# The first three tiles' stages of a fused attention and mixture-of-experts block put into a new order

## The chip, the cores and the metric

One NeuronCore of a Trainium2 chip runs the whole program. The metric is the time of one execution on the device in microseconds (us); less is better. The engines are TensorE (PE; its weight loads are PEld), VectorE (DVE), ScalarE (ACT), GpSimd (POOL) and SyncE (SP, which here only issues DMAs). Each runs its own instruction stream in order, and they wait for one another on semaphores.

## What is computed

Input x is [2, 1024, 128]: two batches b of 1024 rows. Everything is float32 at the borders.

```python
mod = (silu(c) @ wmod).reshape(2, 6, 1, 128)          # sa, ca, ga, sb, cb, gb; |ga|, |gb| >= 0.25
h = layernorm(x) * (1 + ca) + sa
q = rope(h @ Wq), k = rope(h @ Wk), v = h @ Wv        # 16 heads of 64; one k and one v for all heads
out = softmax(causal(q k^T / 8)) v                    # per head
x = x + ga * (out @ Wo)
h = layernorm(x) * (1 + cb) + sb
comb = top-2 of 8 softmax router weights of h @ gate.T
x = x + gb * sum_e comb[:, e] * (h @ expert_w[e].T + expert_b[e])
```

## The kernel before

**Tiles and parts.** The rows are cut into 8 tiles t of 128 rows (both batches together). A part p = 2t + b is one tile of one batch, and a group G = 2p + g is the half of a part's 16 heads with g = 0 or 1. Tile 0 is G 0 to 3, tile 1 is G 4 to 7, tile 2 is G 8 to 11; G 12 is the first of tile 3. Group G of tile t has t + 1 blocks of keys, so it has t + 1 units (G, i), where a unit is the scores of 8 heads against one block of 128 keys.

**Stages.** Work is cut into named stages, tuples such as ("unit", 4, 1). For each engine the builder walks one list, ORDER, and emits that engine's share of each stage, so ORDER fixes the order within every engine, the DMA queue of SP too. What stage does what:

- stats1, norm1, norm1T, tab, q0, q, kv: statistics of a tile (DVE, then four small POOL instructions), the normalisation (ACT), its transpose (PE) with the copy out to h1T (ACT), the transposed rotation tables (PE, copied by ACT), and the projections (PE).
- rope (t, b): DVE multiplies the projected q by the tables (L997, L1004, into q_cos and q_sin), POOL adds the two (L1249), and then SP issues 8 DMAs (feed, L406) that bring the rows to their places in qT. Tile 0 takes another way, q0, with no DMA. kv has the products on DVE (L976, L978), the sum on POOL (L1239) and a rounded copy on ACT (L825).
- cast (p): ACT copies qT to q_r (L836; for tile 0 L829) for the cheaper pass of scores that only looks for maxima. It waits for the feed's DMAs.
- max (p, m): PE computes scores for one job of pairs of heads (L542, L550 for the mask), DVE takes their maxima (L914, L911). mT (p): PE transposes the maxima (L640) and DVE spreads them to shift (L1014).
- unit (G, i): PE puts the shift and the scores into one buffer (L491, L496), ACT takes the exponential into P (L781), POOL masks the block on the diagonal (L1188) and adds up the blocks (L1195, L1198). pv (G): products with v (PE L518), copied by ACT to o_raw (L843).
- sums, rT, wo: the softmax denominators (PE L650, DVE L1023), their spreading (PE L672, DVE L1031 to oT), and the output projection (PE L691, DVE L1041 adds it to x_sb). scale_wo and scale_we (POOL L1206, L1216) fold the gates into weights.
- stats2, norm2, norm2T, router, top, combT, bias, expert, mix: the second half, the mixture of experts.

**Buffers.** All of TensorE's results go through four accumulation buffers X0 to X3, handed out in rotation over the stages of ORDER that fill one. ledger() works this out from ORDER, and TensorE's stage waits in take() until the stage that had this buffer last has been read by its reader. With another order each stage stands behind another predecessor.

**What else sets the order.** P has 10 slots; the exponential of unit u waits for the product and the sum of unit u - 10. Slots 6 to 9 hold raw weights at the start, so the exponential of the ninth unit (6, 0) waits for wo_scaled and that of the tenth (6, 1) for we_scaled. On ScalarE the cast of a part stands in ORDER among exponentials and copies, and all that is behind it waits with it.

**The list itself.** early_order() holds the stages of tile 0 and a few of tile 1, written out by hand; program_order() takes it and then places the stages of groups 4 to 31 by rules: each has a group, and within it goes among the units, sorted by rank() ahead of pv, or after it.

Of the kernel before, what the change touches and what calls it, by code (L numbers as in the profile page):

```python
# [9 lines left out]
EXPERTS, TOPK = 8, 2  # L10
# [20 lines left out]
def key_blocks(G):  # L31

    j = tile_of(G)
    return [j] + list(range(j))
# [41 lines left out]
def max_jobs(p):  # L76

    width = (p // 2 + 1) * T
    jobs = []
    if width > BANK:  # L80
        jobs += [(0, BANK, i, i + 1) for i in range(PAIRS)]
    c0 = 0 if width <= BANK else BANK
    n = BANK // (width - c0)
    return jobs + [(c0, width, i, min(i + n, PAIRS)) for i in range(0, PAIRS, n)]
# [15 lines left out]
            "top": 5, "bias": 5, "expert": 6, "mix": 6, "q": 8, "mod": 8, "rope": 8, "max": 9}[name]  # L100


def early_order():


    order = [("silu",), ("stats1", 0), ("mod", 0), ("stats1", 1), ("back",), ("norm1", 0), ("norm1T", 0), ("tab", 0),
             ("q0", 0), ("norm1", 1), ("q0", 1), ("kv", 0), ("cast0", 0), ("q0", 2), ("max", 0, 0), ("norm1T", 1),
             ("tab", 1), ("turn",), ("mT", 0, 0, 1), ("q0", 3), ("unit", 0, 0), ("cast0", 1), ("kv", 1), ("q", 1, 0),
             ("rope", 1, 0), ("max", 0, 1), ("cast", 1), ("mT", 0, 1, 2), ("max", 1, 0), ("max", 1, 1), ("unit", 1, 0),
             ("pv", 0), ("q", 1, 1), ("mT", 1, 0, 2), ("mod", 1), ("unit", 2, 0), ("pv", 1), ("unit", 3, 0), ("stats1", 2),  # L110
             ("norm1", 2), ("gates",), ("rope", 1, 1), ("pv", 2), ("sums", 0, 0, 2), ("norm1T", 2), ("tab", 2), ("cast", 2),
             ("scale_wo", 0), ("pv", 3), ("rT", 0, 0, 2), ("kv", 2)]
    order += [("max", 2, m) for m in range(len(max_jobs(2)))]
    return order + [("mT", 2, 0, 2), ("cast", 3), ("scale_wo", 1), ("wo", 0)]


def program_order():

    order = early_order()
    during = {G: [] for G in range(GROUPS)}  # L120
    between = {G: [] for G in range(GROUPS)}
    before = {G: [] for G in range(GROUPS)}
    after = {G: [] for G in range(GROUPS)}

    def at(where, G, *stage):
        where[G].append(stage)


    for p in range(1, PARTS - 1):
        at(before, 2 * p + 2, "sums", p, 0, 2)  # L130
        at(after, 2 * p + 2, "rT", p, 0, 2)
        at(before, 2 * p + 3, "wo", p)

    for p in range(3, PARTS):
        jobs = [("max", p, m) for m in range(len(max_jobs(p)))]
        where = [4] if p == 3 else [6, 7] if p == 4 else [2 * p - 3, 2 * p - 2]
        for n, G in enumerate(where):
            mine = jobs[len(jobs) * n // len(where):len(jobs) * (n + 1) // len(where)]
            most = len(key_blocks(G))
            during[G] += mine[:most]  # L140
            before[G] += mine[most:]
        at(after, where[-1], "mT", p, 0, 2)
    at(after, 4, "scale_we", 0)
    at(after, 5, "scale_we", 1)
    for t in range(2, TILES):
        if t > 2:
            at(before, max(4 * t - 10, 4), "stats1", t)
            if t > 3:
                at(between, 4 * t - 9, "norm1", t)
                at(before, 4 * t - 9, "norm1T", t)  # L150
            else:
                at(after, 4, "norm1", t)
                at(after, 4, "norm1T", t)
            at(after, 4 * t - 8, "tab", t)
            at(before, 4 * t - 7, "kv", t)
        G0, G1 = max(4 * t - 6, 4), max(4 * t - 4, 5)
        at(before, G0, "q", t, 0)
        at(before, G0, "rope", t, 0)
        at(after, max(4 * t - 5, 5), "cast", 2 * t)
        at(before, G1, "q", t, 1)  # L160
        at(before, G1, "rope", t, 1)
        at(after, max(4 * t - 3, 6), "cast", 2 * t + 1)
    for t in range(TILES - 1):
        at(before, 4 * t + 5, "stats2", t)
        if t < TILES - 2:
            at(between, 4 * t + 6, "norm2", t)
            at(before, 4 * t + 6, "norm2T", t)
            at(before, 4 * t + 7, "router", t)
            for k in range(TOPS):
                at(between, 4 * t + 8, "top", t, k)  # L170
            at(before, 4 * t + 8, "combT", t)
            at(after, 4 * t + 8, "bias", t)
            at(before, 4 * t + 9, "expert", t, 0)
            at(before, 4 * t + 9, "mix", t, 0, 0, EXPERTS)
            at(before, 4 * t + 10, "expert", t, 1)
            at(before, 4 * t + 10, "mix", t, 1, 0, EXPERTS)
    t = TILES - 2
    at(after, 29, "norm2", t)
    at(after, 29, "norm2T", t)
    at(before, 30, "router", t)  # L180
    for k in range(TOPS):
        at(before, 30, "top", t, k)
    at(after, 30, "combT", t)
    at(before, 31, "stats2", 7)
    at(before, 31, "bias", t)
    at(before, 31, "expert", t, 0)
    at(before, 31, "mix", t, 0, 0, EXPERTS)
    at(after, 30, "sums", 15, 0, 1)
    for G in range(4, GROUPS):
        n, jobs, small = len(key_blocks(G)), during[G], between[G]  # L190
        gaps = max(n - 1, 1)
        for i in range(n):
            order.append(("unit", G, i))
            order += jobs[len(jobs) * i // n:len(jobs) * (i + 1) // n]
            if (G, i) == (GROUPS - 1, 3):
                order.append(("rT", 15, 0, 1))
            if i < gaps:
                order += small[len(small) * i // gaps:len(small) * (i + 1) // gaps]
        order += sorted(before[G], key=rank) + [("pv", G)] + after[G]
    order += [("norm2", 7), ("sums", 15, 1, 2), ("pv_more", 31, 1), ("norm2T", 7), ("rT", 15, 1, 2), ("pv_more", 31, 2),  # L200
              ("router", 7)]
    order += [("top", 7, k) for k in range(TOPS)]
    order += [("pv_more", 31, 3), ("wo", 15), ("combT", 7), ("take", 15), ("wo_more", 15), ("stats2", 8), ("bias", 7),
              ("expert", 6, 1), ("mix", 6, 1, 0, EXPERTS), ("norm2", 8), ("expert", 7, 0), ("norm2T", 8),
              ("mix", 7, 0, 0, 4), ("router", 8), ("expert", 7, 1)]
    order += [("top", 8, k) for k in range(4)]
    for k in range(4):
        order += [("mix", 7, 0, 4 + k, 5 + k), ("top", 8, 4 + k)]
    return order + [("combT", 8), ("bias", 8), ("mix", 7, 1, 0, EXPERTS)]

# [7 lines left out]

TOPS = 8
ORDER = program_order()


# [1090 lines left out]
```

## Time and profile before

| | |
|---|---|
| median of 3 runs | 568.58 us (568.48 to 568.94) |
| the profiled execution | 568.94 us, its span 567.1 us |
| busy in the span: PE / DVE / ACT / POOL | 530.8 / 364.6 / 225.5 / 365.9 us |
| mean granted TensorE clock | 0.981 |

The span goes from the first to the last instruction; 1.84 us of the profiled execution lie outside it. Busy time of an engine counts its instructions' own time. The granted clock is that of TensorE as a share of 2.4 GHz; 0.50 is its lower level, 1.2 GHz. Idle time of an engine off the critical chain costs nothing.

### The profile page before, as it was taken

To read this page: it belongs to the slowest core of one execution; us is meant where nothing else is said; L and a number is where in the kernel's file an instruction comes from. 1 tells how busy PE (TensorE), PEld (TensorE's weight loads), DVE (VectorE), ACT (ScalarE), POOL (GpSimd) and SP (SyncE) were. 2 spreads that over 40 slices of the span, in tenths; PEclk is the share of its full clock that TensorE was granted. 3 is DMA by queue.
4 is the path that set the end of the run, shared out by engine and by line. 5 is a ranking of instruction groups with operands and counts; after the bars stand their busy time and mean duration, and the time that the engine had idled before them with its cause. 6 is when DMAs were issued, how large, how long until landed. Compare 5 with 4: busy or idle time off the path is not lost.

```text
span 567.1 us, 10059 instructions
## 1 busy us (share of the span) xinstructions
PE 530.8 (94%) x3941; PEld 302.3 (53%) x3941; DVE 364.6 (64%) x650; ACT 225.5 (40%) x331; POOL 365.9 (65%) x266
## 2 busy tenths in 40 slices
PE   5887798989999999999999999999999999989995
PEld 4653665646555565555556545545544544434642
DVE  2543575777867877676768667756855855419456
ACT  3322334433444344543245424442543552562511
POOL 2522568646657767667877679679787877865511
PEclk9977899999999999999999999999999999999998
DMA  7510202202010201010010100100100000000000
GB/s 178 145 37 1 57 11 62 62 1 57 8 41 0 57 7 42 2 38 6 6 38 1 37 6 2 43 0 1 38 6 7 0 1 1 2 5 1 6 5 14
DMA packets 26382, 14.64 MB, mean 26 GB/s; under 512 B 16345, under 2 KB 22241, under 8 KB 26337
## 3 DMA queue, kind: packets, MB, share of 16 engines
q1 hardware_dynamic: 25232, 13.85, 10.2%
q8 instruction: 31, 0.51, 0.4%
q10 hardware_dynamic: 1104, 0.17, 0.2%
q14 instruction: 15, 0.11, 0.1%
HBM read 5.61 MB, written 1.05 MB: 12 GB/s over the span
## 4 chain that ended last, share of the span: by engine, by line
PE 82%; DVE 9%; issue 3%; ACT 2%; POOL 2%; DMA 0%; SPq 0%; DVEq 0%; POOLq 0%; ACTq 0%
PE X L518 21%; PE X L496 20%; PE X L491 7%; PE X L542 7%; PE X L691 6%; PE X L737 4%; PE X L629 4%; PE X L672 3%; DVE max_neg L914 3%; PE X L650 2%; PE X L550 2%; DVE oT L1031 1%; PE X L618 1%; PE X L598 1%; ACT P L781 1%
## 5 line engine op out<-in xcount | busy, mean ns | idle before, releaser
L1198 POOL TENSOR_TENSOR P_sum<-P_sum,P 128x1024 f32<-128x1024 f32 x74 | 176.2, 2382 | 10.6
L781 ACT ACTIVATE P<-X 128x1024 f32<-128x1024 f32 x144 | 147.0, 1023 | 79.0 <-PE X L496 74.7
L911 DVE TENSOR_REDUCE max_part<-X 128x2 f32<-128x1024 f32 (+3 forms) x108 | 126.6, 1184 | 50.7 <-PE X L550 31.2
L496 PE MATMUL X<-qT,kT 64*128 64x512 f32 x576 | 149.7, 594 | 0.0
L518 PE MATMUL X<-P,v_sb 128*64 128x512 f32 x560 | 127.0, 598 | 0.0
L542 PE MATMUL X<-k_r,q_r 64*128 64x512 f32 (+3 forms) x384 | 112.9, 599 | 2.2 <-ACT q_r L829 1.9
L1188 POOL TENSOR_SCALAR_AFFINE_SELECT P<-P 128x1024 f32<-128x1024 f32 x28 | 30.7, 1096 | 96.1 <-ACT P L781 96.1
L843 ACT COPY o_raw<-X 128x512 f32<-128x512 f32 x32 | 18.8, 588 | 156.6 <-PE X L518 156.6
L491 PE MATMUL X<-shift,ones_r 64*128 64x512 f32 x288 | 74.2, 502 | 3.9 <-DVE shift L1014 2.1
L518 PEld LDWEIGHTS X<-P,v_sb 128*64 128x64 f32 x560 | 37.4, 136 | 68.7 <-issue 67.2
L1195 POOL TENSOR_TENSOR P_sum<-P 128x1024 f32<-128x1024 f32 x28 | 66.2, 2365 | 10.8 <-ACT P L781 9.6
L496 PEld LDWEIGHTS X<-qT,kT 64*128 64x128 f32 x576 | 57.0, 188 | 11.3 <-issue 4.1
L914 DVE TENSOR_REDUCE max_neg<-X 128x2 f32<-128x768 f32 (+3 forms) x44 | 48.5, 1124 | 16.4 <-PE X L550 16.4
L542 PEld LDWEIGHTS X<-k_r,q_r 64*128 64x128 f32 x384 | 37.6, 190 | 38.6 <-issue 29.2
L1031 DVE TENSOR_TENSOR oT<-o_raw,X 128x512 f32<-128x512 f32 x32 | 20.6, 683 | 41.3 <-PE X L672 41.3
L491 PEld LDWEIGHTS X<-shift,ones_r 64*128 64x128 f32 x288 | 28.8, 187 | 32.6 <-issue 15.7
L1249 POOL TENSOR_TENSOR q_cos<-q_cos,q_sin 128x1024 f32<-128x1024 f32 x14 | 33.0, 2355 | 8.8 <-DVE q_sin L1004 8.7
L691 PEld LDWEIGHTS X<-wo_g,oT 128*128 128x128 f32 x256 | 31.4, 200 | 9.0 <-ACT P L781 4.5
L691 PE MATMUL X<-wo_g,oT 128*128 128x128 f32 x256 | 34.5, 290 | 1.0 <-DVE oT L1031 1.0
L550 PE MATMUL X<-mask_half,ident_half 64*128 64x128 bf16 (+1 forms) x512 | 33.8, 212 | 0.0
L737 PE MATMUL X<-we_g,h2T 128*128 128x512 f32 x64 | 30.5, 602 | 0.0
L550 PEld LDWEIGHTS X<-mask_half,ident_half 64*128 64x128 bf16 x512 | 15.3, 97 | 27.2 <-issue 24.9
(119 smaller groups left out, 564.5 us busy)
## 6 DMA issues: line engine op xcount, KB each, us to landing
qT<-q_cos SPq DMA_DIRECT2D x112, 64.0 KB, 2.0
rows<-sin_k_dram SPq DMA_DIRECT2D x24, 64.0 KB, 2.3
out_dram<-out_sb SPq DMA_DIRECT2D x16, 64.0 KB, 1.6
x_sb<-x_dram SPq DMA_DIRECT2D x2, 384.0 KB, 5.0
rows<-cos_k_dram SPq DMA_DIRECT2D x8, 64.0 KB, 2.4
P<-wq_dram SPq DMA_DIRECT2D x2, 256.0 KB, 3.7
P<-wo_dram SPq DMA_DIRECT2D x1, 512.0 KB, 7.2
P<-expert_w_dram SPq DMA_DIRECT2D x1, 512.0 KB, 7.9
```

The lines of the kernel that those rows point to most:

```text
L491: nc.tensor.matmul(to[:, e * BANK:(e + 1) * BANK], ones_r[rows, :], shift[rows, p % 2, 4 * g:4 * g + 4, :].rearrange("p n t -> p (n t)"), ...
L496: last = nc.tensor.matmul(to[:, e * BANK:(e + 1) * BANK], kT[rows, b, kb * T:(kb + 1) * T], qT[rows, j % 2, b, :, 2 * g:2 * g + 2, :], sta ...
L518: last = nc.tensor.matmul(to[e * DH:(e + 1) * DH, 0:BANK], v_sb[:, b, kb, :], source[:, e * BANK:(e + 1) * BANK], start=(at == 0), stop=(a ...
L542: last = nc.tensor.matmul(to[:, at:at + width], q_r[rows, p % 2, i // 2 % 2, 2 * (i // 4) + i % 2, :], k_r[rows, b, c0:c1], start=True, st ...
L550: last = nc.tensor.matmul(to[:, at - T + half * DH:at], ident_half[rows, half, :], mask_half[rows, half, half * DH:T], start=False, stop=( ...
L691: last = nc.tensor.matmul(to[:, 0:DIM], oT[:, p % 2, n, :], wo_g[:, b, pair, :], start=(n == 0), stop=(n == PAIRS - 1))
L737: nc.tensor.matmul(to[:, half * BANK:(half + 1) * BANK], h2T[:, t % 2, b, :], we_g[:, b, 4 * half:4 * half + 4, :].rearrange("p e d -> p ( ...
L781: nc.scalar.activation(P[u % RING][:], X[AT["unit", G, i][0]][:], ACT.Exp, scale=SCALE).then_inc(probs, 1)
L911: nc.vector.tensor_reduce(max_part[:, int(c0 > 0), :, i0:i1], chunks, AX.X, ALU.max)\
L914: nc.vector.tensor_reduce(max_neg[:, p % 2, :, i0:i1], chunks, AX.X, ALU.max, negate=True)\
L1195: nc.gpsimd.tensor_tensor(total, P[(u - 1) % RING][:], P[u % RING][:], ALU.add).then_inc(summed, 1)
L1198: nc.gpsimd.tensor_tensor(total, total, P[u % RING][:], ALU.add).then_inc(summed, 1)
```

## The change

early_order() goes away. In its place stands a list EARLY of 186 stages, from the first one to pv 11, which is the end of tile 2. program_order() builds the rest by its rules as before, leaves out what is in EARLY, and puts it behind. EARLY holds exactly the stages that stood ahead of ("cast", 8) and ("unit", 12, 0) before, so from there on the list is the same one. No instruction is added or taken away, no operand's size changes, and the buffers X are handed out by the same rule. Within the stretch the stages of TensorE, DVE, ACT, POOL and SP stand in another order, and with that the stages that follow each other in a buffer.

```diff
@@ -100,23 +100,40 @@
             "top": 5, "bias": 5, "expert": 6, "mix": 6, "q": 8, "mod": 8, "rope": 8, "max": 9}[name]
 
 
-def early_order():
-
-
-    order = [("silu",), ("stats1", 0), ("mod", 0), ("stats1", 1), ("back",), ("norm1", 0), ("norm1T", 0), ("tab", 0),
-             ("q0", 0), ("norm1", 1), ("q0", 1), ("kv", 0), ("cast0", 0), ("q0", 2), ("max", 0, 0), ("norm1T", 1),
-             ("tab", 1), ("turn",), ("mT", 0, 0, 1), ("q0", 3), ("unit", 0, 0), ("cast0", 1), ("kv", 1), ("q", 1, 0),
-             ("rope", 1, 0), ("max", 0, 1), ("cast", 1), ("mT", 0, 1, 2), ("max", 1, 0), ("max", 1, 1), ("unit", 1, 0),
-             ("pv", 0), ("q", 1, 1), ("mT", 1, 0, 2), ("mod", 1), ("unit", 2, 0), ("pv", 1), ("unit", 3, 0), ("stats1", 2),
-             ("norm1", 2), ("gates",), ("rope", 1, 1), ("pv", 2), ("sums", 0, 0, 2), ("norm1T", 2), ("tab", 2), ("cast", 2),
-             ("scale_wo", 0), ("pv", 3), ("rT", 0, 0, 2), ("kv", 2)]
-    order += [("max", 2, m) for m in range(len(max_jobs(2)))]
-    return order + [("mT", 2, 0, 2), ("cast", 3), ("scale_wo", 1), ("wo", 0)]
+
+
+EARLY = [
+    ("stats1", 0), ("silu",), ("mod", 0), ("norm1", 0), ("back",), ("norm1T", 0), ("tab", 0), ("stats1", 1), ("q0", 0),
+    ("kv", 0), ("norm1", 1), ("q0", 1), ("q0", 2), ("cast0", 0), ("q0", 3), ("turn",), ("max", 0, 0), ("tab", 1),
+    ("norm1T", 1), ("mT", 0, 0, 1), ("mod", 1), ("cast0", 1), ("cast", 1), ("stats1", 2), ("unit", 0, 0), ("max", 0, 1),
+    ("q", 1, 0), ("rope", 1, 0), ("kv", 1), ("mT", 0, 1, 2), ("max", 1, 0), ("max", 1, 1), ("unit", 1, 0), ("pv", 0),
+    ("mT", 1, 0, 2), ("tab", 2), ("gates",), ("norm1", 2), ("stats1", 3), ("unit", 2, 0), ("cast", 2), ("unit", 3, 0),
+    ("norm1T", 2), ("q", 1, 1), ("pv", 1), ("pv", 2), ("rope", 1, 1), ("scale_wo", 0), ("sums", 0, 0, 2), ("max", 2, 0),
+    ("max", 2, 1), ("rT", 0, 0, 2), ("max", 2, 2), ("max", 2, 3), ("pv", 3), ("sums", 1, 0, 2), ("cast", 3),
+    ("scale_wo", 1), ("kv", 2), ("mT", 2, 0, 2), ("wo", 0), ("tab", 3), ("unit", 4, 0), ("stats1", 4), ("max", 3, 0),
+    ("unit", 4, 1), ("max", 3, 1), ("q", 2, 0), ("pv", 4), ("rope", 2, 0), ("norm1", 3), ("max", 3, 2), ("scale_we", 0),
+    ("unit", 5, 0), ("rT", 1, 0, 2), ("unit", 5, 1), ("max", 3, 3), ("norm1T", 3), ("wo", 1), ("stats2", 0), ("kv", 3),
+    ("mT", 3, 0, 2), ("scale_we", 1), ("q", 2, 1), ("pv", 5), ("rope", 2, 1), ("sums", 2, 0, 2), ("cast", 4),
+    ("unit", 6, 0), ("unit", 6, 1), ("norm2", 0), ("max", 4, 0), ("max", 4, 1), ("q", 3, 0), ("norm2T", 0), ("norm1", 4),
+    ("rope", 3, 0), ("unit", 7, 0), ("unit", 7, 1), ("max", 4, 2), ("rT", 2, 0, 2), ("max", 4, 3), ("cast", 5),
+    ("max", 4, 4), ("pv", 6), ("router", 0), ("max", 5, 0), ("max", 5, 1), ("max", 4, 5), ("max", 4, 6), ("wo", 2),
+    ("top", 0, 0), ("max", 4, 7), ("norm1T", 4), ("max", 5, 2), ("max", 5, 3), ("mT", 4, 0, 2), ("pv", 7), ("max", 5, 4),
+    ("max", 5, 5), ("cast", 6), ("top", 0, 1), ("unit", 8, 0), ("top", 0, 2), ("top", 0, 3), ("unit", 8, 1),
+    ("top", 0, 4), ("top", 0, 5), ("unit", 8, 2), ("max", 5, 6), ("q", 3, 1), ("top", 0, 6), ("top", 0, 7),
+    ("rope", 3, 1), ("sums", 3, 0, 2), ("combT", 0), ("pv", 8), ("bias", 0), ("max", 5, 7), ("unit", 9, 0),
+    ("rT", 3, 0, 2), ("unit", 9, 1), ("max", 6, 0), ("max", 6, 1), ("unit", 9, 2), ("max", 6, 2), ("wo", 3),
+    ("mT", 5, 0, 2), ("expert", 0, 0), ("unit", 10, 0), ("cast", 7), ("stats2", 1), ("mix", 0, 0, 0, 8), ("max", 6, 3),
+    ("unit", 10, 1), ("max", 6, 4), ("unit", 10, 2), ("max", 6, 5), ("max", 6, 6), ("pv", 9), ("sums", 4, 0, 2),
+    ("tab", 4), ("stats1", 5), ("expert", 0, 1), ("norm2", 1), ("mix", 0, 1, 0, 8), ("norm2T", 1), ("kv", 4),
+    ("rT", 4, 0, 2), ("max", 6, 7), ("q", 4, 0), ("norm1", 5), ("unit", 11, 0), ("rope", 4, 0), ("max", 7, 0),
+    ("unit", 11, 1), ("unit", 11, 2), ("max", 7, 1), ("max", 7, 2), ("wo", 4), ("norm1T", 5), ("mT", 6, 0, 2),
+    ("router", 1), ("max", 7, 3), ("pv", 10), ("pv", 11),
+]
 
 
 def program_order():
 
-    order = early_order()
+    order = []
     during = {G: [] for G in range(GROUPS)}
     between = {G: [] for G in range(GROUPS)}
     before = {G: [] for G in range(GROUPS)}
@@ -206,7 +223,9 @@
     order += [("top", 8, k) for k in range(4)]
     for k in range(4):
         order += [("mix", 7, 0, 4 + k, 5 + k), ("top", 8, 4 + k)]
-    return order + [("combT", 8), ("bias", 8), ("mix", 7, 1, 0, EXPERTS)]
+    order += [("combT", 8), ("bias", 8), ("mix", 7, 1, 0, EXPERTS)]
+    early = set(EARLY)
+    return EARLY + [stage for stage in order if stage not in early]
```

## Rows read from the trace of the kernel before

**Rows 1.** The page: span, TensorE's busy share and clock in 40 slices of 14.2 us.
```profile
span 567.1 us, 10059 instructions
...
PE   5887798989999999999999999999999999989995
...
PEclk9977899999999999999999999999999999999998
```

**Rows 2.** Busy time of TensorE by stretches: from:to, length, busy (instructions), clock.
```profile
0.00:7.74 7.74, 0.99 (x5) 1.00 0.71 164
7.74:168.67 160.93, 143.23 (x1186) 0.95 0.21 50
168.67:540.00 371.33, 367.39 (x2649) 1.00 0.06 13
540.00:567.10 27.10, 19.20 (x108) 0.91 0.03 10
```

**Rows 3.** Waits of TensorE, 0 to 200 us: total, times, longest.
```profile
PE X L640 <- DVE max_neg L914: 6.6, 4, 3.0
...
PE X L518 <- DVE q_sin L1004: 3.0, 1, 3.0
PE X L491 <- DVE shift L1014: 2.1, 2, 1.5
PE X L542 <- ACT q_r L829: 1.9, 1, 1.9
PE X L629 <- ACT P L781: 1.6, 1, 1.6
```

**Rows 4.** Busy time of TensorE in the stretches at the lower clock.
```profile
33.30:40.10 6.80, 6.80 (x50) 0.50 0.33 77
47.80:53.60 5.80, 5.60 (x16) 0.50 0.01 3
67.40:70.80 3.40, 3.38 (x16) 0.50 0.08 12
```

**Rows 5.** The same, a light stretch and the later part of the stretch.
```profile
17.69:31.50 13.81, 9.78 (x94) 1.00 0.31 71
...
77.56:168.67 91.11, 86.03 (x729) 1.00 0.16 37
```

**Rows 6.** Timeline of TensorE: start, length, what [idle before it, and releaser].
```profile
26.77 2.00 PE L629 MATMUL X<-h1T,wq_sb 128*128 128x128 f32 x16
28.71 0.33 PE L542 MATMUL X<-k_r,q_r 64*128 64x128 f32 x2
...
32.46 0.33 PE L640 MATMUL X<-ident_sb,max_neg 128*128 128x128 f32 x1 [2.59 <-DVE max_neg L914]
...
168.67 0.50 PE L491 MATMUL X<-shift,ones_r 64*128 64x512 f32 x2
```

**Rows 7.** Timeline of DVE around the first rope stage.
```profile
28.91 1.22 DVE L997 TENSOR_TENSOR q_cos<-X,table 128x1024 f32<-128x1024 f32 x1 [1.05 <-PE X L629]
30.06 1.21 DVE L1004 TENSOR_TENSOR q_sin<-X,table 128x1024 f32<-128x1024 f32 x1
31.19 1.22 DVE L914 TENSOR_REDUCE max_neg<-X 128x8 f32<-128x1024 f32 x1
```

**Rows 8.** Timeline of GpSimd: the sum of rope (1, 1).
```profile
56.16 2.35 POOL L1249 TENSOR_TENSOR q_cos<-q_cos,q_sin 128x1024 f32<-128x1024 f32 x1
```

**Rows 9.** Busy time of GpSimd by stretches.
```profile
7.74:168.67 160.93, 85.67 (x73) 0.95 0.21 50
168.67:540.00 371.33, 272.47 (x160) 1.00 0.06 13
```

**Rows 10.** Timeline of ScalarE: the cast behind that rope's feed.
```profile
65.73 1.05 ACT L836 CAST q_r<-qT 128x1024 fp32r<-128x1024 f32 x1 [1.65 <-DMA qT<-q_cos]
```

**Rows 11.** Timeline of SP: the eight DMAs of one feed.
```profile
82.65 4.95 SPq L406 DMA_DIRECT2D qT<-q_cos  x8
```

**Rows 12.** The page's group of exponentials: count, busy, mean ns, idle before.
```profile
L781 ACT ACTIVATE P<-X 128x1024 f32<-128x1024 f32 x144 | 147.0, 1023 | 79.0 <-PE X L496 74.7
```

## The prediction

> **What bounds the kernel now.** I read the page first: how busy TensorE is in each slice. It stands at 9 tenths from about 140 us to the end of the 38th slice, and at 5 to 9 tenths before that, and its clock dips only in the first six slices and at the very end [rows 1]. Then I asked for the stretches. The stages that the change permutes end where TensorE starts unit (12, 0), at 168.67 us [rows 6]. From there to 540 us TensorE is busy 367.39 of 371.33 us, so it alone sets that part's length, and an order of other stages can't do much there. Between 7.74 us (its first transpose of normalised rows) and 168.67 us it is busy 143.23 of 160.93 us, so 17.70 us are idle [rows 2]. The first 7.74 us wait for loads and the first statistics, which the change can't hurry: the list's first stages hang on the same transfers.
>
> The waits name the idle time [rows 3]. On the maxima: 6.6 us in four waits, of which 2.59 us [rows 6] and 2.99 us (the longest) are the large ones. On the rotation of part 3: 2.97 us. Then 1.88 us for the first cast, 1.65 us for an exponential, 1.53 us (of 2.1 in two) for a shift. These six are 13.61 us; the other 4.09 us are a dozen waits of 0.2 to 1.0 us. Last I asked for the clock. After the three longest waits TensorE runs at the lower level for 6.80, 5.60 and 3.38 us of busy time, 15.78 us in all [rows 4]. The same matmuls at the upper level take half of that, so the lower clock costs another 7.89 us. Thus at most 17.70 + 7.89 = 25.59 us lie in this stretch.
>
> **The change, part by part.** No instruction comes or goes, so TensorE's own work stays: 143.23 - 7.89 = 135.3 us at the upper clock. What changes is who is behind whom. I walked the new list stage by stage for each engine, with durations from rows: a q projection holds TensorE for 28.71 - 26.77 = 1.94 us [rows 6], a rope stage holds DVE for 31.19 - 28.91 = 2.28 us and a maximum of 1024 columns 1.23 us [rows 7], an exponential 1.02 us [rows 12], a sum of rope on GpSimd 2.35 us [rows 8]. Where two engines meet I let the later one win. For each of the six large waits:
>
> First cast (1.88 us). Before, TensorE goes from q0 2 straight to max (0, 0) and waits for the cast. Now kv 0 comes one projection earlier and q0 3 stands between. Its 1.7 us are useful work; max (0, 0) starts at about 19.6 us, as before, with one projection more done. All 1.88 us go, but for some 0.1.
>
> Maxima of part 0 (2.59 us). Before, DVE does rope (1, 0), 2.28 us, ahead of the maximum of (0, 1), and the transpose mT waits. Now max (0, 1) is ahead of q (1, 0) on both engines, so DVE takes the maximum while TensorE projects, and mT (0, 1, 2) stands behind kv 1 as well. The rope is later relative to the maxima, but its sum on GpSimd ends at about 32.3 us in my walk, no later than now.
>
> Rotation of part 3 (2.97 us). Before, pv 1 takes the buffer of q (1, 1), whose reader on DVE stands behind the gates' small chain and stats1 2. Now both of these come some 15 us earlier, and the buffer of q (1, 1) passes to max (2, 0) only after pv 1, pv 2 and sums 0: about 3.0 us of TensorE work over 2.28 us of rope.
>
> Maxima of part 2 (2.99 us). Before, four maxima in a row, 1.23 us each on DVE for 0.6 each on TensorE, then mT 2. Now pv 3, sums 1 and kv 2 (about 3.3 us) stand between max (2, 3) and mT 2. In the walk DVE is done at 50.05 us and TensorE reaches mT 2 at 50.25: covered, by little. If the cover fails, it costs at most what lags, some 0.5 us for each DVE instruction more in front.
>
> Exponential (1.65 us). Before, (6, 1) waits for the second scaling of the expert weights on GpSimd. In the walk that scaling ends at about 74.6 us, and the scores of (6, 1) at 76.8.
>
> Shift of part 4 (1.53 us). Now pv 7, max (5, 4) and max (5, 5), 2.6 us, lie between mT 4 and unit (8, 0), and DVE has two maxima and the shift ahead of it, about 3 us. I count it as gone, with a doubt.
>
> What the new order adds. The wait for mT (0, 0, 1) comes earlier in the list's work: TensorE has tab 1 and norm1T 1 to do while DVE takes the maximum; the walk leaves 0.7 us. Another 0.3 us is left ahead of unit (1, 0). One wait is put into a queue: cast 2 on ScalarE waits for the feed of part 2, and behind it stand the exponential of (3, 0) and the copy of norm1T 2, which pv 2 and sums 0 need. A feed took 4.95 us for SP to issue [rows 11], and from the end of the sum on GpSimd to the cast 65.73 - 58.51 = 7.2 us [rows 8, 10]. With the sum done at 32.3 us the cast starts at 39.5, the exponential ends at 41.5, and TensorE would come to pv 2 at 41.3: about nothing, but with no slack. The later casts have 1 to 5 us of slack in the walk. The queue of SP holds six feeds and two sets of table rows in the stretch, with gaps of more than 7 us between sums: no queueing. The first statistics now go ahead of silu on DVE, which puts mod 0 off by some 0.5 us, under the wait for the normalised rows that follows it before 7.74 us anyway: nothing. GpSimd has 85.67 us of work in the stretch [rows 9]; in about 140 us that is 61%, so it keeps up. DVE's four maxima in a row now overlap products; its total is unchanged.
>
> The sum: 13.61 (six waits) + 7.89 (clock, since no gap of the walk is above 1 us) - 1.0 (new waits), the small 4.09 us left as they are: 20.5 us gained. The walk itself, whose steps are rounded, puts unit (12, 0) at 148 to 149 us instead of 168.67, which agrees. The profiled execution took 568.94 us with a span of 567.1 and 1.84 around it; 568.94 - 20.5 = 548.4, and as it stands 0.06% above the median of 568.58, I say **548.1 us**.
>
> Bounds. Above: the small waits go too, 24.6 us. Below: half of the six waits come back in other places, 13.61 / 2 = 6.8, which leaves 13.7. I take 20.5, nearer the top, because the later part of the old order shows what well interleaved stages do here: 86.03 busy of 91.11 us at clock 1.00 from 77.56 us on [rows 5]; and that is before its own 1.65 and 1.53 are mended.
>
> **The rivals.** Micro-gaps hold the clock down (chance 10%). The new order still cycles four buffers with some twenty short stops. If TensorE falls to its lower level as often as before without a long wait ahead of it, the 7.89 us stay: 20.5 - 7.9 = 12.6, 556.0 us. The rows speak against it: from 17.69 to 31.50 us TensorE is busy only 9.78 of 13.81 us and keeps the upper level [rows 5], and all three falls come right after a wait of 2.6 us or more. The Trainium skill, in TensorE: Matmul & The Clock Gate, under the failure mode of cycling through the accumulation queue, says that short stops between groups of matmuls are enough to make the clock swing between its levels; by that rule the gain would be the 12.6 us. The stretch just named does not bear it out here, so I leave it at this chance.
>
> Waits return elsewhere (18%). The handovers that the walk covers by 0.2 to 0.5 us (mT 2, pv 2, unit (8, 0)) slip, and push a wait above 2.5 us that takes the clock along. Half of the six waits and one fall of 3.4 us: gain 20.5 - 6.8 - 3.4 = 10.3, 558.3 us at the far end, 552 with a third of it.
>
> Given back later (3%): behind unit (12, 0) another engine sets the pace, and the lead melts to nothing; 568.6 us. GpSimd would be the one, 272.47 of 371.33 us [rows 9]; at 73% it has room, and TensorE's idle time there is 3.94 us, so I see no place for it.
>
> Slower (4%): the casts behind the feeds. Six feeds fall in the stretch, each with a cast in front of exponentials on ScalarE, and by the walk their slacks are about 0, 1, 2.6, 2, 3 and 4.6 us, 13.2 in all. The gain is used up when six times the lateness less 13.2 reaches 20.5, at 5.6 us of lateness each, that is feeds of 12.8 us in place of 7.2. At 14 us each it would be 6 x 6.8 - 13.2 - 20.5 = 7.1 us slower, 575.7 us, and the clock would fall too. Against it: a feed in the trace spends 4.95 of its 7.2 us in issuing, which the change doesn't touch.
>
> **How the numbers follow.** My forecast, gains of 17 to 24.6 us, has 62%; the small waits going further still 3%; micro-gaps 10%, returning waits 18%, given back 3%, slower 4%. The range from 544.5 to 556.5 us takes the forecast, the micro-gaps and most of the returning waits, and leaves some 2 in 10 out. A measurement of this kernel can tell 0.2%, 1.1 us, from no change. Faster by more than that: 62 + 3 + 10 + 18 = 93%; within: 3%; slower: 4%.
>
> **What would show it.** Right: TensorE starts unit (12, 0) at 147 to 151 us; its clock is 1.00 in all of 20 to 80 us; no wait of TensorE above 1.2 us after 8 us; the waits on max_neg of 2.59 and 2.99 us and on q_sin are gone; behind unit (12, 0) the trace is the old one, shifted. Wrong: a slice at clock 0.5 to 0.9 in the first 80 us (micro-gaps or returned waits); a wait of the exponential of (3, 0) or of q_r on the feed's DMA of several us; new waits on P_sum or masked blocks, which would make GpSimd late; or a start of unit (12, 0) as forecast with an end that isn't, which would make the lead worthless.

## The result, and the profile after

The new order takes 544.52 us (median of 4 runs, 543.0 to 546.29) against 568.76 us beside it, a ratio of 0.9573 with a 95% interval of 0.9551 to 0.9594. I had said 548.1 us and a range from 544.5 to 556.5. The direction and most of the mechanism held, but the gain is larger than forecast: by the ratio, 0.9573 x 568.58 = 544.3 us, just under the range, and the plain median lies on its edge. So the number was too cautious, and the question is where the nearly 4 us beyond it come from.

The page of the new kernel, span and slices, answers to [rows 1]:

```profile
span 543.7 us, 10059 instructions
...
PE   5998999999999999999999999999999999989994
...
PEclk9998999999999999999999999999999999999999
```

TensorE is now at 9 tenths from the second slice on, but for the fourth and for the end, and the clock dips in that fourth slice alone. The stretches that answer to [rows 2] (from:to, length, busy, clock):

```profile
7.65:145.37 137.72, 134.33 (x1186) 0.99 0.25 59
145.37:516.60 371.23, 367.28 (x2647) 1.00 0.06 13
516.60:543.70 27.10, 19.23 (x108) 0.95 0.03 10
```

Unit (12, 0) starts at 145.37 us instead of 168.67 [rows 6]. What is behind it has kept its length, 371.23 for 371.33 us and the same last 27.1 us: the lead of 23.3 us is the whole difference of the spans, 567.1 - 543.7 = 23.4. Nothing is given back. The waits of TensorE up to 200 us, which answer to [rows 3]:

```profile
PE X L581 <- DVE silu L954: 5.3, 1, 5.3
PE X L537 <- ACT P L800: 1.8, 1, 1.8
PE X L600 <- ACT normed L804: 1.3, 1, 1.3
PE X L659 <- DVE max_neg L933: 0.8, 2, 0.6
PE X L510 <- ACT P L800: 0.3, 1, 0.3
PE X L510 <- DVE shift L1033: 0.2, 1, 0.2
PE X L669 <- DVE oT L1050: 0.2, 1, 0.2
```

The first and the third row end by 7.65 us, ahead of the stretch. In it the six long ones are gone, and most of the small ones. One new wait stands out, ahead of pv 2. TensorE, then ScalarE, around it, and TensorE's clock behind it:

```profile
39.70 1.08 PE L537 MATMUL X<-P_sum,v_sb 128*64 128x512 f32 x4
42.57 1.91 PE L537 MATMUL X<-P_sum,v_sb 128*64 128x512 f32 x4 [1.79 <-ACT P L800]
```

```profile
36.58 1.02 ACT L800 ACTIVATE P<-X 128x1024 f32<-128x1024 f32 x1
40.55 1.05 ACT L855 CAST q_r<-qT 128x1024 fp32r<-128x1024 f32 x1 [2.94 <-DMA qT<-q_cos]
41.50 1.02 ACT L800 ACTIVATE P<-X 128x1024 f32<-128x1024 f32 x1
```

```profile
42.60:46.00 3.40, 3.40 (x36) 0.51 0.00 0
```

ScalarE has (2, 0)'s exponential done at 37.60 us, then waits 2.94 us at cast 2 for the feed, with (3, 0)'s exponential behind it. TensorE waits 1.79 us, and in this execution its clock goes to the lower level for 3.40 us right after, which costs 1.7 us.

### The profile page after: what moved, and what is told of

It is laid out like the page before. It is cut to its first block, busy times and chain, and to the rows that moved or that the text cites. A ratio compares the mean times of both kernels' runs of the same rounds, so it can differ in the third digit from the quotient of the medians.

```text
span 543.7 us, 10059 instructions
## 1 busy us (share of the span) xinstructions
PE 521.9 (96%) x3941; PEld 298.2 (55%) x3941; DVE 363.8 (67%) x650; ACT 225.2 (41%) x331; POOL 365.4 (67%) x266
## 3 DMA queue, kind: packets, MB, share of 16 engines
HBM read 5.61 MB, written 1.05 MB: 12 GB/s over the span
## 4 chain that ended last, share of the span: by engine, by line
PE 86%; DVE 6%; issue 2%; ACT 2%; DMA 1%; SPq 1%; POOL 1%; POOLq 0%; DVEq 0%; ACTq 0%
PE X L537 22%; PE X L515 21%; PE X L510 8%; PE X L561 7%; PE X L710 5%; PE X L756 5%; PE X L648 4%; PE X L669 3%; PE X L691 3%; PE X L569 2%; PE X L637 2%; DVE max_neg L933 2%; PE X L617 1%; DVE oT L1050 1%; DMA qT<-q_cos 1%
## 5 line engine op out<-in xcount | busy, mean ns | idle before, releaser
L930 DVE TENSOR_REDUCE max_part<-X 128x2 f32<-128x1024 f32 (+3 forms) x108 | 126.6, 1183 | 50.7 <-PE X L569 31.2
L515 PE MATMUL X<-qT,kT 64*128 64x512 f32 x576 | 147.9, 588 | 0.0
L561 PE MATMUL X<-k_r,q_r 64*128 64x512 f32 (+3 forms) x384 | 110.5, 589 | 0.1
L710 PEld LDWEIGHTS X<-wo_g,oT 128*128 128x128 f32 x256 | 29.9, 191 | 8.4 <-ACT P L800 4.5
L710 PE MATMUL X<-wo_g,oT 128*128 128x128 f32 x256 | 32.9, 281 | 1.0 <-DVE oT L1050 1.0
L569 PEld LDWEIGHTS X<-mask_half,ident_half 64*128 64x128 bf16 x512 | 14.9, 95 | 26.2 <-issue 23.3
```

The lines of the kernel that those rows point to most:

```text
L515: last = nc.tensor.matmul(to[:, e * BANK:(e + 1) * BANK], kT[rows, b, kb * T:(kb + 1) * T], qT[rows, j % 2, b, :, 2 * g:2 * g + 2, :], sta ...
L561: last = nc.tensor.matmul(to[:, at:at + width], q_r[rows, p % 2, i // 2 % 2, 2 * (i // 4) + i % 2, :], k_r[rows, b, c0:c1], start=True, st ...
L569: last = nc.tensor.matmul(to[:, at - T + half * DH:at], ident_half[rows, half, :], mask_half[rows, half, half * DH:T], start=False, stop=( ...
L710: last = nc.tensor.matmul(to[:, 0:DIM], oT[:, p % 2, n, :], wo_g[:, b, pair, :], start=(n == 0), stop=(n == PAIRS - 1))
L930: nc.vector.tensor_reduce(max_part[:, int(c0 > 0), :, i0:i1], chunks, AX.X, ALU.max)\
```

## The experiments

**The cast behind the exponential.** In the new list cast 2 is moved by two places:

```diff
-    ("unit", 2, 0), ("cast", 2), ("unit", 3, 0), ("norm1T", 2), ("q", 1, 1), ...
+    ("unit", 2, 0), ("unit", 3, 0), ("norm1T", 2), ("cast", 2), ("q", 1, 1), ...
```

> The new order, with the cast of part 2 moved on ScalarE from ahead of the exponential of (3, 0) to behind the copy of norm1T 2. Theory (the cast waits 2.94 us for the feed's DMAs and holds the exponential, so TensorE waits 1.79 us ahead of pv 2 and its clock falls right after it in some executions): that wait goes, the clock stays at the upper level in every execution, so the spread of the runs shrinks and the time is 1.8 us below the undisturbed runs of the new order (543.0 to 543.5) and 3.5 to 4.5 below the others: 540.5 to 542 us. Rival (pv 2 would wait anyway, for the mask on GpSimd or its buffer, and the fall of the clock has nothing to do with the wait): 543 to 546 us with the same spread.

Measured: 542.52 us (median of five executions, 541.48 to 544.57), ratio 0.954 (0.9517 to 0.9563), span of the profiled execution 539.6. A sixth execution took 1049.54 us at a granted clock of 1.0. It isn't among the five, there is no trace of it, and its cause is open. ScalarE of this kernel:

```profile
36.11 2.11 ACT L800 ACTIVATE P<-X 128x1024 f32<-128x1024 f32 x2
38.12 0.80 ACT L832 ACTIVATE h1T<-X,mod_cols 128x128 f32<-128x128 f32 x2
40.05 1.05 ACT L855 CAST q_r<-qT 128x1024 fp32r<-128x1024 f32 x1 [1.12 <-DMA qT<-q_cos]
```

TensorE's stretches up to unit (4, 0) and from there to unit (12, 0):

```profile
7.60:51.66 44.06, 42.67 (x411) 1.00 0.43 107
51.66:141.30 89.64, 89.48 (x779) 1.00 0.17 38
```

The wait at pv 2 is gone, and unit (12, 0) starts 4.1 us earlier in the profiled execution. The three executions with a mean clock of 0.997 or 0.998 took 541.5 to 542.5 us, close to the theory's 540.5 to 542. But two more, at 0.994, took 544.2 and 544.6: the spread did not shrink, and the theory's claim that the clock would stay up in every execution failed. So the wait was real, and it was not the only place where the clock falls. Because of that scatter the interval of the ratio overlaps with the new order's own (0.9542 to 0.9572, below), and what shows the gain is the two traces.

**The new order once more.**

> The new order once more, beside the others. Theory of two kinds of execution: times fall in two groups, some 543.0 to 543.5 us with a mean clock of 0.996 and some 545.5 to 546.3 us with 0.992 to 0.994, the second being those in which the clock falls after the wait at pv 2. Rival: a continuous scatter that doesn't go with the clock.

Measured: 544.34 us (543.55 to 545.91), ratio 0.9557 (0.9542 to 0.9572). Runs with a clock of 0.996 took 543.55 to 544.4 us, those with 0.993 and 0.994 545.91 and 544.34: the time goes with the clock, though not in two clean groups. The profile of this run shows another place. TensorE's clock in two stretches, then its longest wait there:

```profile
23.95:27.25 3.30, 3.30 (x30) 0.50 0.19 32
42.00:45.00 3.00, 1.60 (x8) 1.00 0.39 69
```

```profile
22.34 0.33 PE L659 MATMUL X<-ident_sb,max_neg 128*128 128x128 f32 x1 [0.62 <-DVE max_neg L933]
22.51 0.96 PE L581 MATMUL X<-silu,wmod_sb 128*128 128x2 f32 x8
```

Here the clock fell at 23.9 us, behind a wait of only 0.62 us and a group of matmuls of two columns, and did not fall behind the wait at pv 2 (1.4 us in this execution). In the first profile it was the other way round.

**The first part alone, and the second alone.** EARLY up to unit (4, 0) with the former order behind it, and the former order up to there with the rest of EARLY behind it:

```diff
+    early = EARLY[:EARLY.index(("unit", 4, 0))]
+    return early + [stage for stage in order if stage not in set(early)]
```

```diff
+    first = order[:order.index(("unit", 4, 0))]
+    then = first + [stage for stage in EARLY if stage not in set(first)]
+    return then + [stage for stage in order if stage not in set(then)]
```

> The new order up to unit (4, 0), which is 43 buffer fills, and from there the former order. TensorE starts unit (4, 0) at 55.77 us in the new trace and at 71.06 in the old one. Theory (each part's gain is its own): 15.3 us of the gain are here, 553 to 554 us. Rival (the lead of the first part is given back, since the former order of tiles 1 and 2 was laid out for later feeds and runs into waits on casts or GpSimd): 556 us or more. Second rival (the lead also mends the waits of the former order's second part): 549 or less.

> The former order up to unit (4, 0), and from there the new one to the end of tile 2. Between unit (4, 0) and unit (12, 0) the new trace takes 89.60 us and the old one 97.61. Theory: 8.0 us of the gain are here, 560 to 561.5 us. Rival (the new second part needs what the first part did early, such as stats1 3, sums 1 and tab 3, and waits for it): less than 5 us of gain.

Measured: 549.54 us, ratio 0.965 (0.9632 to 0.9669), and 562.04 us, ratio 0.9877 (0.9856 to 0.9898). Unit (4, 0) in the two profiles:

```profile
53.44 0.50 PE L529 MATMUL X<-shift,ones_r 64*128 64x512 f32 x2
```

```profile
72.40 0.50 PE L530 MATMUL X<-shift,ones_r 64*128 64x512 f32 x2
```

The spans are 547.6 and 560.3 us, 19.5 and 6.8 us below the old one. The first part gives more than the 15.3 I expected, for two reasons. In its execution the clock stays up and the wait at pv 2 is 1.4 instead of 1.79 us, so unit (4, 0) comes 2.3 us earlier than in the new kernel's profile, 17.6 us before the old one; and the new first part holds sums 1 and tab 3 (1.6 us of TensorE's time), which the old one did later. That is 19.2 of 19.5. The second part, less these 1.6 of its apparent 8.0, should give 6.4: it gives 6.8. Neither part needs the other. By the medians the two gains, 19.4 and 6.9 us, add up to 26.3, 1.7 more than the 24.6 of the new order beside them. The executions of the first part alone all have a mean clock of 0.996 to 0.998, those of the new order 0.993 to 0.996. Why the clock fares better there is open.

**The clock apart from the waits.** In the kernel before, matmuls are put into the two long waits for maxima:

```diff
                 elif name == "mT":
+                    to, filled = take(stage)
+                    if stage in (("mT", 0, 1, 2), ("mT", 2, 0, 2)):
+                        for _n in range(9):
+                            nc.tensor.transpose(to[:, BANK:BANK + T], ident_sb[:], ident_sb[:])
                     ...
-                    to, filled = take(stage)
```

> The kernel before, with nine transposes of the identity (0.22 us each, 2.0 us in all) issued by TensorE into an unused part of its buffer ahead of its two long waits for maxima, mT (0, 1, 2) and mT (2, 0, 2). The waits end when they ended; only their emptiness goes. Theory (an empty wait of 2.6 us or more is what takes the clock down): the falls at 33.3 and 67.4 us go, (6.80 + 3.38) / 2 = 5.1 us are gained, 563.5 to 564.5 us, and the fall after pv 1's wait at 45 to 48 us stays. Rival (the clock falls from the low work of the stage as a whole): no gain or up to 2 us lost, 569 to 571 us.

Measured: 565.93 us, ratio 0.9933 (0.9904 to 0.9961), 3.8 us gained by the ratio, of 5.1 expected. TensorE's timeline around the two waits, then its clock by stretches:

```profile
29.89 1.20 PE L637 MATMUL X<-ident_sb 128*128 128x128 f32 x9
32.55 0.33 PE L643 MATMUL X<-ident_sb,max_neg 128*128 128x128 f32 x1 [1.46 <-DVE max_neg L917]
...
61.20 1.20 PE L637 MATMUL X<-ident_sb 128*128 128x128 f32 x9
64.26 0.47 PE L643 MATMUL X<-ident_sb,max_neg 128*128 128x128 f32 x1 [1.85 <-DVE max_neg L917]
64.52 3.40 PE L694 MATMUL X<-wo_g,oT 128*128 128x128 f32 x16
```

```profile
34.00:37.00 3.00, 3.00 (x34) 1.00 0.30 70
...
46.00:48.00 2.00, 2.00 (x6) 0.50 0.00 0
...
64.00:67.00 3.00, 2.74 (x13) 0.52 0.16 26
```

The nine transposes take 1.20 us and not the 2.0 that I had counted on, so each wait is filled by less than half: 1.46 of 2.59 us and 1.85 of 2.99 are left. The first fall of [rows 4] is gone, the one behind pv 1 stays. The third stays too: mT (2, 0, 2) and all that is behind it come some 3.2 us earlier, 64.26 instead of 67.42 us, and the fall with them. The spans differ by 3.3 us (567.1 and 563.8), close to the 3.4 us of the first fall. So the theory came true at one wait of two. With no wait ended earlier, 1.20 us of matmuls inside a wait kept the clock up behind it at 33 us, and the same 1.20 us did not at 64 us. In one of the five executions, 563.33 us at a mean clock of 0.991 where the others have 0.985 to 0.987, more of the lower clock went. What decides between the two is not shown.

**One stage moved.** In the kernel before:

```diff
-             ("q", 1, 0), ("rope", 1, 0), ("max", 0, 1), ("cast", 1), ...
+             ("max", 0, 1), ("q", 1, 0), ("rope", 1, 0), ("cast", 1), ...
```

> The kernel before with one stage moved: max (0, 1) ahead of q (1, 0) and rope (1, 0). Theory: the 2.59 us wait goes and with it the fall of the clock over 6.80 us, 3.4 us; the rope's sum ends 1 us later but its feed isn't on the path there: 6 us gained, 562.5 to 564 us. Rival (max (0, 1) now waits for its own cast and for q0 3's reader, and the wait only moves): under 3 us gained, 566 us or more.

Measured: 564.66 us, ratio 0.9921 (0.9895 to 0.9947), 4.5 us gained by the ratio and 5.0 by the medians, of 6 expected. In its timeline of TensorE the transpose of the maxima waits for nothing, the next unit waits a little, and pv 1's wait is where it was:

```profile
30.43 0.27 PE L640 MATMUL X<-ident_sb,max_neg 128*128 128x128 f32 x1
...
33.73 0.50 PE L491 MATMUL X<-shift,ones_r 64*128 64x512 f32 x2 [0.98 <-DVE shift L1014]
...
43.84 1.98 PE L518 MATMUL X<-P_sum,v_sb 128*64 128x512 f32 x4 [2.97 <-DVE q_sin L1004]
```

2.59 of wait and 3.4 of clock, less the new 0.98, would be 5.0. The mechanism is shown, and what the forecast for this run lacked is the new wait.

**TensorE's own work.** The two profiles differ in one more thing that no wait explains: busy time at the upper clock (next section). The new order has 18 places up to unit (12, 0) at which a stage whose matmuls use 64 rows of weights (unit, max, rT) is followed by one with all 128; the old has 26. The first question is whether the work differs at all. The kernel with only the first part new answers it: from unit (4, 0) to unit (12, 0) it runs the former order, and the new kernel and the one with only the second part new run the same stages in the new one, all at the upper clock. In the order former, new, new:

```profile
53.44:149.22 95.78, 91.00 (x778) 1.00 0.16 36
```

```profile
55.77:145.37 89.60, 89.44 (x777) 1.00 0.17 38
```

```profile
72.40:162.02 89.62, 89.47 (x778) 1.00 0.17 38
```

The same work is 1.5 us shorter in the new order, which has 13 of the places there for 18. Small matmuls ahead of every unit test the cause, in the new order:

```diff
                 to, _ = take(("unit", G, i))
+                nc.tensor.matmul(to[:, 0:2], ident_sb[:], ident_sb[:, 0:2], start=True, stop=True)
```

```diff
                 to, _ = take(("unit", G, i))
+                for e in range(2):
+                    rows = slice(e * DH, (e + 1) * DH)
+                    nc.tensor.matmul(to[:, e * BANK:e * BANK + 2], ident_sb[rows, :], ident_sb[rows, 0:2], start=True, stop=True)
```

> The new order, with one more matmul ahead of the matmuls of each of the 144 units: two columns of output, weights of all 128 rows, into the unit's own buffer, overwritten at once. 117 of the units follow a stage whose matmuls use 64 rows (unit, max, rT). Theory (two stages of 64-row matmuls overlap at their border, since the halves of the rows run side by side, and a stage over all 128 rows between them ends that): each costs its own 0.2 us and 0.25 us of lost overlap at the 117 places: 144 x 0.2 + 117 x 0.25 = 58 us, 603 us. Rival (only its own time counts): the same as the next run or less, since that one issues twice as many matmuls.

> The control: at the same 144 places two such matmuls, one with weights of rows 0 to 63, one of rows 64 to 127. They can run beside each other and beside their neighbours. Theory: their own 0.2 us each at most, 144 x 0.2 = 29 us, 573 us or less, some 25 us or more below the run with all 128 rows. Rival: equal to or above it.

Measured: 604.97 us (ratio 1.0613, 1.0575 to 1.0651) with one matmul over all rows, 573.77 us (1.008, 1.0058 to 1.0102) with two over half of them. The second is 29.4 us above the new order's 544.34, 0.20 us for each of 144 places. The first issues half as many matmuls and costs 31.2 us more: 31.2 / 117 = 0.27 us for each place where it parts two stages of 64 rows. That is the price of the border, for the places that these runs part: all 117 lie ahead of a unit, 88 behind a max, 26 behind a unit and 3 behind an rT.

**Fewer borders.** On top of the kernel with cast 2 moved, two more moves in the rules for groups 4 to 31, which now take effect behind unit (12, 0), and both together. There the borders go from 44 to 34, 31 and 21.

```diff
-        order += sorted(before[G], key=rank) + [("pv", G)] + after[G]
+        order += sorted(before[G], key=rank) + [("pv", G)] + sorted(after[G], key=lambda stage: stage[0] == "rT")
```

```diff
-            "top": 5, ..., "rope": 8, "max": 9}[name]
+            "top": 5, ..., "rope": 8, "max": -1}[name]
```

> The new order with the cast of part 2 moved, once more, as the base of the three beside it. 541.5 to 544.5 us, the lower end where the mean clock is 0.997.

> That base, with rT (64 rows) put last among the stages behind pv in groups 12 to 31, so that it stands next to the first unit of the next group. 10 fewer places behind unit (12, 0) where a stage of 64-row matmuls is followed by one over 128 rows. Theory (each such place costs 0.27 us, from the two runs with small matmuls put between): 2.7 us below the base, 539 to 541 us. Rival (rT later makes oT late for wo, or DVE reads shift and oT in a bad order): at the base or above it.

> That base, with the max jobs that are left over behind the units put first instead of last among the stages ahead of pv. 13 fewer such places. Theory: 3.5 us below the base, 538 to 540 us. Rival (several maxima in a row make TensorE wait for DVE, 1.2 us each against 0.5 us on TensorE, as at the 2.99 us wait of the kernel before): at the base or above it.

> That base with both moves, 23 fewer such places. Theory: 23 x 0.27 = 6.2 us below the base, 535.5 to 538 us, which would beat all kernels so far by more than 1%. Rival: as in the two above, at the base or above it.

Measured: 542.21 us for the base (ratio 0.9538, 0.9515 to 0.9561), 539.97 with rT moved (0.9481, 0.9459 to 0.9503), 542.67 with the maxima moved (0.953, 0.9507 to 0.9553), 540.93 with both (0.9512, 0.9495 to 0.9529). The clock of the first 30 us differs from execution to execution, so I compare the stretch behind unit (12, 0) up to the last 27.1 us; the fences are in the order base, rT, maxima, both:

```profile
141.46:512.70 371.24, 367.29 (x2647) 1.00 0.06 13
```

```profile
144.12:512.30 368.18, 364.74 (x2648) 1.00 0.06 14
```

```profile
143.88:514.60 370.72, 365.52 (x2648) 1.00 0.06 14
```

```profile
143.72:511.40 367.68, 363.00 (x2649) 1.00 0.06 14
```

With rT moved the stretch is 3.06 us shorter and busy time 2.55 less, for 10 borders: the price of 0.27 holds. With the maxima moved busy time falls by 1.77 for 13 borders, half the price, and idle time rises from 3.95 to 5.20 us: of the 3.5 us expected 0.5 are left, and by the medians nothing (542.67 against 542.21), as the rival had it. Both together give 3.56 of 6.2, so that forecast, 535.5 to 538 us, missed too. The two moves make different neighbours: rT moved puts 10 more rT ahead of a unit, a kind of place that the small matmuls had priced; the maxima moved puts 13 more max stages behind another max, which they had not. So 0.27 is not the price of every border. That the maxima's are worth half is measured, why is not. The version with rT moved has the lowest median of all kernels run here and beats both the kernel before (568.92 us beside it) and the new order; over its own base it leads by 2.2 us by the medians, and the two intervals just don't meet.

## Why the prediction was right in direction and too small

By terms, for the stretch from the first transpose of rows to unit (12, 0), 160.93 us before and 137.72 after, a gain of 23.21 us:

| term | forecast | measured |
|---|---|---|
| six long waits | 13.61 gone | gone |
| small waits, 4.09 us | stay | 1.60 of idle time left beside the new wait |
| new waits | 1.0 (0.7 + 0.3) | 1.79 at pv 2 (0.62 and 0.24 are in the row above) |
| idle time in sum | 12.6 less | 17.70 - 3.39 = 14.31 less |
| lower clock | 7.89 less | 7.89 - 1.70 = 6.19 less |
| TensorE's own work | the same | 135.34 - 132.63 = 2.71 less |

Idle time fell by 1.7 us more than forecast and the clock gave 1.7 us less, so these two together give 20.5 us both as forecast and as measured. The last row is nearly the whole miss of the profiled execution, 548.4 forecast for it and 545.58 measured. The median, 544.52, lies another 1.1 us lower, since this execution is one of those in which the clock falls.

**The step that failed is that TensorE's own work stays.** I took 143.23 - 7.89 = 135.3 us as fixed, because no instruction comes or goes. But stages of 64-row matmuls overlap at their borders, and the order decides how many borders there are. The new one has 8 fewer. Five of them lie from unit (4, 0) on, where the same work is 1.56 us shorter (91.00 and 89.44), 0.31 each if all of it is theirs. For all 8 the price of 0.27 gives 2.2 of the 2.71 us. That is an estimate: of the 8 pairs of 64-row stages that the new order gains, 3 stand ahead of a unit, the kind that was priced, 4 ahead of an rT and 1 ahead of a max. With the wait and the falls out of the way (the profile with cast 2 moved) the work is 132.15 us, 3.2 less than forecast. The rest, 0.5 to 1.0 us, is open; a start after each idle gap is a candidate that I didn't test. The rows that should have warned me were there, in the timeline of TensorE of the kernel before:

```profile
83.72 0.50 PE L491 MATMUL X<-shift,ones_r 64*128 64x512 f32 x2 [0.30 <-DVE oT L1031]
84.02 1.05 PE L496 MATMUL X<-qT,kT 64*128 64x512 f32 x4
84.76 0.55 PE L491 MATMUL X<-shift,ones_r 64*128 64x512 f32 x2
85.12 1.04 PE L496 MATMUL X<-qT,kT 64*128 64x512 f32 x4
86.09 1.16 PE L691 MATMUL X<-wo_g,oT 128*128 128x128 f32 x8
```

The unit ahead of another unit takes 84.76 - 83.72 = 1.04 us, the same work ahead of wo, over 128 rows, 86.09 - 84.76 = 1.33 us. The second unit starts 0.31 us before the scores ahead of it end (84.02 + 1.05), wo only 0.07 us before (85.12 + 1.04).

**The range.** The forecast of gains from 17 to 24.6 us goes down to 544.0 us, and 544.3 lies inside it; the range stated began at 544.5. That the upper gain comes so near is luck: it was made of the small waits alone, with nothing for the work. Unit (12, 0) came at 145.37 us, ahead of the 147 to 151 that I had named as the sign.

**Small waits.** I left the 4.09 us as they were, to be cautious. Most of them went too, 2.5 us: from unit (4, 0) on, the new kernel is busy 89.44 of 89.60 us. The bound of 24.6 us counted that, but not the work above.

**The cast behind the feed.** "About nothing, but with no slack" was 1.79 us. The walk was right on the chain and its order. What it had wrong is the price of the feed, 7.2 us from the end of the sum to the cast. GpSimd's sum, then SP issuing the feed, in the new kernel:

```profile
29.55 2.36 POOL L1268 TENSOR_TENSOR q_cos<-q_cos,q_sin 128x1024 f32<-128x1024 f32 x1 [2.02 <-DVE q_sin L1023]
```

```profile
31.95 5.02 SPq L425 DMA_DIRECT2D qT<-q_cos  x8
```

The sum ended at 31.91 us, 0.4 before the 32.3 of the walk, and SP began at once. The cast started at 40.55, 8.6 us behind the sum, and 8.2 to 8.6 in the other traces of this first part. TensorE was ready at 40.78, earlier than my 41.3. Why this feed lands later than the one I took the price from is open. A step without slack in a rounded walk should carry a price of its own, and with it that of a fall of the clock.

**The clock.** The three falls of [rows 4] are gone, as forecast; a fall elsewhere costs 1.7 us in part of the executions. The rival of micro-gaps, which I gave 10%, did not occur as priced: the lower clock costs 1.70 us in the profiled execution and not 7.89. A mild form of it is there, the fall behind a wait of 0.62 us. The Trainium skill, in TensorE: Matmul & The Clock Gate, under the failure mode of cycling through the accumulation queue, tells of short idle times, frequent enough, that make the clock swing between its levels. This fall agrees with it in that the wait was short; but it happened once in a stretch, not again and again, and in some executions not at all. My claim that no gap above 1 us means no fall was wrong.

**The long waits** are all gone. For one of them, the maxima of part 0, the reason given was tested by itself, by the move of one stage in the old order; for the others it is the forecast borne out by the trace, and the two halves of the list gave their gains apart. Silu behind the statistics cost nothing. The rival of returning waits, 18%, did occur at one of the three places that it named, pv 2, and there the clock fell with it in some executions: 1.79 + 1.70 = 3.5 us in the profiled one, far less than the 10.2 us of its far end. The rivals in which the gain is given back, or the casts make it slower, did not occur: the rest of the kernel kept its length to 0.1 us.

## What to carry to other kernels

When only the order changes, don't take the bound engine's work as fixed: on TensorE count how often stages that use half of the rows stand next to each other, and price each kind of border from the trace. Walk the list by rows, but give every step that comes out with no slack a price, and a DMA a range and not one figure. In an in-order queue put an instruction that waits for a DMA behind those that are ready, if what needs it is farther off.

## What the runs showed of the hardware

Two neighbouring stages of matmuls over 64 rows overlap, and parting them by a small one over all 128 rows costs 0.27 us more than two small ones over 64 rows each (604.97 against 573.77 us, 117 places, all ahead of a unit). Moving 10 rT stages next to a unit took 2.55 us off TensorE's busy time, moving 13 max stages next to another max 1.77.

The clock went to its lower level for 3.30 us behind a wait of 0.62 us and a group of matmuls of two columns in one execution, and stayed up there in another, in which it fell behind a wait of 1.79 us instead. In the kernel before, 1.20 us of matmuls inside a wait of 2.6 us, 1.46 of it left empty, kept the clock up behind it; the same inside a wait of 3 us, 1.85 left empty, did not.
